# The dt broadcast of a selective scan: two matmuls on 24 rows of their own row tiles, behind one wait

## The chip, the cores and the metric

One Trainium2 chip, all 8 cores. The batch of 64 sequences is split over them, 8 sequences a core, and no core talks to another. The metric is the device time of the slowest core in microseconds. Engines are named TensorE (PE in the profile; PEld is its weight load), VectorE (DVE), ScalarE (ACT), GpSimd (POOL) and SyncE (SP).

## The reference, cut to what matters

A small language-model tower: an embedding of 64 columns projected to 256, a layer norm, a state-space block with residuals, and a feed-forward block with a low-rank product term. The part around the change is the scan of the state-space block, over 256 positions, with D = 256 channels and N = 64 states:

```python
A = -jnp.exp(A_log)
dt = jax.nn.softplus(jnp.einsum('bsd,ed->bse', x_conv, W_dt) + b_dt)
Bm = jnp.einsum('bsd,nd->bsn', x_conv, W_B)
Cm = jnp.einsum('bsd,nd->bsn', x_conv, W_C)

def step(h, inp):
    dt_t, xc_t, B_t, C_t = inp
    A_bar = jnp.exp(A * dt_t[..., None])
    h = A_bar * h + xc_t[..., None] * B_t[:, None, :]
    y_t = jnp.einsum('bdn,bn->bd', h, C_t) + xc_t * Dp
    return (h, y_t)
...
y = jnp.swapaxes(ys, 0, 1) * jax.nn.silu(z)
y = jnp.einsum('bsd,ed->bse', y, W_out)
...
h = jnp.einsum('bsd,hd->bsh', x, W1) + scale * jnp.einsum('bsd,bhd->bsh', x, m1) + b1
h = jax.nn.gelu(h, approximate=False)
out = jnp.einsum('bsh,oh->bso', h, W2) + scale * jnp.einsum('bsh,boh->bso', h, m2) + b2
```

## The kernel before, in words

**State.** A core's 8 sequences are four groups of two; the 128 partitions are two sequences times 64 states. The groups are split into two halves (`HALVES`), e = 0 and 1, and a half's state is a tile of 128 partitions by 2 groups x 256 channels = 512 columns.

**One scan step** T needs, for each half e:
- the dt broadcast: `scan_dt` (L1313 to L1326) spreads dt of the step over the 64 states, by a matmul of a 0/1 matrix `SEL` with the row buffer `RM`, into the PSUM bank `DT[e]`;
- `AR`: ScalarE's exponential of `DT[e]` times A (L850, 128x512);
- `V` = AR times the old state: VectorE (L1072), of whose first half GpSimd does 256 columns (L624);
- `U`: the outer products of x and B, `scan_u` (L1328 to L1338), two matmuls a half over 24 rows of `LS` and `RM`, into the bank `U[e]`;
- `HR` = V + U, the new state (VectorE, L1080);
- `Y`: `scan_y` (L1340 to L1353), four products with C of 32 columns each, added up in one bank.

**The row buffer.** `RM` holds, for each 16 positions, the three bf16 parts of x (nine rows) and of dt (three rows) for each of two sequences: 24 rows (`NROW`). Four such blocks stand at partitions 0, 32, 64 and 96, one for each pair of position half h and state half e (`row_tile`, L346). The other rows are zeroed once and stay zero. `SEL` has ones at the dt rows of the wanted block alone, so a matmul over all 128 rows picks one block.

**Units, steps and the order of the work.** 32 steps are a unit; there are 8. Around the scan steps of unit m, the front end of unit m + 1 (`LATE`: z, dt, B, C, the split into parts) and m + 2 (`EARLY`) and the back end of unit m - 1 (`BACK`: output projection, hidden layer, output) are done in pieces, each at the step number of a unit that the tables at the head of the file give it (L79 to L104). Each engine runs its own instructions in program order. On TensorE a step is U of this step, Y of the step before, the pieces of this step number, and then the dt broadcast of two steps ahead (`LEAD`). Hidden-layer chunks stand at steps 14 to 19, 21 and 22; z at step 4, the output projection at 5 and 7, the dt product at 7 and 8; the output layer at steps 26 to 30.

**Waits.** `a_ready` counts the exponentials (two to start with, two a step). Each `DT` bank is single: half e of step T may be written once the exponential of half e of step T - 1 has read it. `h_done` counts new states: U of a half waits until HR of the step before has read its bank. The rows of the next unit are written to memory by SyncE after GpSimd's last part (step 25, L406) and read back (L415), and the first dt broadcast of a unit waits for them (`rl_loaded`, at step 30 of the unit before).

Of the kernel before, what the change touches and what calls it, by code (L numbers as in the profile page):

```python
# [15 lines left out]
HALVES = 2  # L16
PH = G // HALVES

T2, Q = 2, 16
# [18 lines left out]
NROW = NB * NROWB  # L38
# [75 lines left out]
def build(nc, idx, table, proj, win, wdtb, wc2, wout, w1, w2, lng, lnb, convw, convb, alog,  # L114
          dp, bdt, b1, b2, scale, ident, sel, own, half, maskq, xs, bs, out):
    ctx = ExitStack()
    with ctx:
        def sb(name, shape, dt=F32):
            return ctx.enter_context(nc.sbuf_tensor(name, shape, dt))

        def sem(name):
            return ctx.enter_context(nc.semaphore(name))
# [22 lines left out]
        SEL = sb("SEL", [128, T2 * HALVES, 128], BF16)  # L145
# [34 lines left out]
        RM = sb("RM", [128, 2, PH, Q, D], BF16)  # L180
# [53 lines left out]
        dt_ready = sem("dt_ready")  # L234
        u_ready = sem("u_ready")
        a_ready = sem("a_ready")
# [44 lines left out]
        def rl_count(n):  # L281

            return (n // 2 + 1) * (READS * 16)
# [62 lines left out]
        def row_tile(h, e):  # L346

            return 32 * (HALVES * h + e)
# [772 lines left out]
        def _(pe):  # L1121
            mm = nc.tensor.matmul
# [190 lines left out]
            def scan_dt(T):  # L1313

                n, local = divmod(T, TU)
                par = n % 2
                if T == 0:
                    nc.tensor.sem_inc(dt_ready, HALVES)
                    return
                if local == 0:  # L1320
                    for h in range(T2):
                        pe.wait_ge(rl_loaded[par][h], rl_count(n))
                for e in range(HALVES):
                    pe.wait_ge(a_ready, HALVES * T + e + 1)
                    mm(DT[e][:, :], SEL[:, HALVES * (local // Q) + e, :], RM[:, par, :, local % Q, :],  # L1325
                       start=True, stop=True).then_inc(dt_ready, 1)  # L1326

            def scan_u(m, t):  # L1328

# [41 lines left out]
            for T in range(lead):  # L1371
                scan_dt(T)
            for m in range(UNITS):
                for t in range(TU):
                    if m or t:
                        scan_u(m, t)
                    if t:
                        scan_y(m, t - 1)
                    elif m:
                        scan_y(m - 1, TU - 1)  # L1380
                    if m:
                        for step in BACK.get(t, []):
                            step(m - 1)
                    if m == UNITS - 1:
                        for step in HALF_STEPS.get(t, []):
                            step(m)
                    if m + 1 < UNITS:
                        for step in LATE.get(t, []):
                            step(m + 1)
                    if m + 2 < UNITS:  # L1390
                        for step in EARLY.get(t, []):
                            step(m + 2)
                    for T in range(m * TU + t + lead, min(m * TU + t + 1 + LEAD[t], SEQ)):
                        scan_dt(T)
                    lead = LEAD[t]
# [93 lines left out]
```

## Time and profile before

| | us |
|---|---|
| median of 3 runs | 1006.5 |
| lowest, highest | 1001.87, 1018.22 |
| span of the profiled execution, slowest core | 1007.9 |
| spans of the 8 cores in it | 986.3 to 1007.9 |
| TensorE busy | 807.7 (80%) |
| VectorE busy | 751.0 (75%) |
| ScalarE busy | 515.9 (51%) |
| GpSimd busy | 372.7 (37%) |

The page gives a span for the profiled execution and no time beside it. The scan loop lasts from about 86 to 976 us of this span; before it stands the first front end, behind it the back end of the last half unit. Busy time of TensorE is the time in which a matmul is in the array by the profiler's model; it is no measure of how much of the array is in use. In the rows below, a name like `DT<-RM,SEL` is output and inputs, and "x2" is the number of instructions merged in a row. The number in brackets is the idle time of the engine before it, and after the arrow what ended it.

### The profile page before, as it was taken

What the parts mean: (1) busy time and instruction counts of PE and PEld (TensorE: products, weight loads), DVE (VectorE), ACT (ScalarE), POOL (GpSimd) and SP (SyncE); (2) the same over time, 40 slices, a digit from 0 to 9 for tenths busy, and PEclk for the clock granted to TensorE, in tenths of its full rate; (3) what the DMA queues carried; (4) which work ended last, traced back from release to release, by engine and by line L of the source; (5) the groups of instructions that cost most, each with busy time, mean ns of one, the idle gap of its engine ahead of it and who ended that gap; (6) DMA issues with size and microseconds to landing.
All of it is one profiled execution on the core that took longest, in us unless ns stands there. A gap on an engine that the chain in (4) does not pass through costs nothing. (4 is left out here: it accounts for less than half of the span.)

```text
span 1007.9 us, 15494 instructions; the slowest of 8 cores (986.3 to 1007.9 us)
## 1 busy us (share of the span) xinstructions
PE 807.7 (80%) x5042; PEld 359.4 (36%) x5042; DVE 751.0 (75%) x1325; ACT 515.9 (51%) x849; POOL 372.7 (37%) x490
## 2 busy tenths in 40 slices
PE   1515878397995999699995999598996999688998
PEld 1402312043442433344442433334343433323356
DVE  4125699497995989598895879689695999499961
ACT  1413565174762667265662577265563676254631
POOL 5221164135542364235442355236332364133310
PEclk9657667597997989897797889899697999889999
DMA  5171022500343012501242011601233012600000
GB/s 146 53 115 23 1 72 41 64 2 6 83 60 43 1 50 54 73 12 27 58 61 43 2 44 49 85 11 27 53 57 41 12 48 52 75 11 1 1 12 11
DMA packets 54659, 42.32 MB, mean 42 GB/s; under 512 B 24401, under 2 KB 50098, under 8 KB 52786
## 3 DMA queue, kind: packets, MB, share of 16 engines
q1 hardware_dynamic: 52194, 36.60, 20.8%
q10 hardware_dynamic: 1872, 4.20, 1.3%
q8 instruction: 40, 0.66, 0.3%
q0 software_dynamic: 512, 0.53, 0.3%
q14 instruction: 41, 0.34, 0.1%
HBM read 21.85 MB, written 19.40 MB: 41 GB/s over the span
## 5 line engine op out<-in xcount | busy, mean ns | idle before, releaser
L850 ACT ACTIVATE AR<-DT,ACOL 128x512 f32<-128x512 f32 x510 | 322.4, 686 | 386.7 <-PE DT L1325 384.5
L1080 DVE TENSOR_TENSOR HR<-V,U 128x512 f32<-128x512 f32 x512 | 327.0, 678 | 183.2 <-PE U L1336 163.5
L624 POOL TENSOR_TENSOR V<-AR,HR 128x256 f32<-128x256 f32 x255 | 193.1, 757 | 493.4 <-DVE HR L1080 410.9
L1072 DVE TENSOR_TENSOR V<-AR,HR 128x256 f32<-128x256 f32 x510 | 332.7, 691 | 0.0
L1325 PE MATMUL DT<-RM,SEL 128*128 128x512 bf16 x510 | 175.1, 422 | 79.5 <-issue 74.5
L1336 PE MATMUL U<-RM,LS 24*128 24x256 bf16 x1024 | 147.3, 293 | 68.8 <-DVE HR L1080 44.6
L1352 PE MATMUL Y<-HR,CS 128*32 128x256 f32 x2048 | 181.6, 430 | 0.9 <-DVE HR L1080 0.9
L1336 PEld LDWEIGHTS U<-RM,LS 24*128 24x128 bf16 x1024 | 41.1, 94 | 216.8 <-DVE HR L1080 127.6
L1325 PEld LDWEIGHTS DT<-RM,SEL 128*128 128x128 bf16 x510 | 41.8, 101 | 168.5 <-issue 118.7
L1296 PE MATMUL BA<-W,HH 128*128 128x256 f32 x240 | 65.6, 409 | 0.0
L1352 PEld LDWEIGHTS Y<-HR,CS 128*32 128x32 f32 x2048 | 42.0, 113 | 63.1 <-issue 61.7
L1296 PEld LDWEIGHTS BA<-W,HH 128*128 128x128 f32 x240 | 43.9, 198 | 21.9 <-issue 16.6
L1271 PE MATMUL BA<-YT,W 128*128 128x256 f32 x112 | 36.6, 455 | 0.0
L1271 PE MATMUL FB<-YT,W 128*128 128x256 f32 x112 | 35.9, 449 | 0.0
L973 DVE SCALAR_TENSOR_TENSOR CV<-XM,CONVW,CV 128x256 f32<-128x256 f32 x48 | 24.7, 554 | 8.0 <-ACT CV L717 8.0
L524 POOL TENSOR_TENSOR PK<-PK,HI 128x384 f32<-128x384 f32 (+1 forms) x32 | 29.2, 930 | 1.7 <-ACT HI L783 1.5
L538 POOL TENSOR_TENSOR LO<-PK,MID 128x384 bf16<-128x384 f32 (+1 forms) x32 | 27.9, 882 | 0.7 <-ACT MID L790 0.7
L850 ACT ACT_TABLE_LOAD x21 | 26.9, 1283 | 0.4
L1271 PEld LDWEIGHTS FB<-YT,W 128*128 128x128 f32 x112 | 21.5, 213 | 15.6 <-issue 12.7
L1271 PEld LDWEIGHTS BA<-YT,W 128*128 128x128 f32 x112 | 21.4, 212 | 14.8 <-issue 10.3
L498 POOL TENSOR_TENSOR CV<-XA,CV 128x256 f32<-128x256 f32 x16 | 14.7, 939 | 31.0 <-DVE CV L982 26.3
L1179 PE MATMUL FB<-WDTB,XCT 128*128 128x256 f32 x64 | 20.4, 447 | 4.4 <-ACT XCT L726 4.4
(151 smaller groups left out, 796.2 us busy)
## 6 DMA issues: line engine op xcount, KB each, us to landing
RM<-rows_x SPq DMA_DIRECT2D x64, 192.0 KB
LS<-rows_b SPq DMA_DIRECT2D x64, 72.0 KB
rows_x<-HI SPq DMA_DIRECT2D x16, 192.0 KB, 2.3
rows_x<-MID SPq DMA_DIRECT2D x16, 192.0 KB, 2.3
rows_x<-LO SPq DMA_DIRECT2D x16, 192.0 KB, 2.3
W<-in_w ACTq DMA_DIRECT2D x2, 1024.0 KB, 9.5
rows_b<-HI SPq DMA_DIRECT2D x16, 96.0 KB, 2.1
rows_b<-MID SPq DMA_DIRECT2D x16, 96.0 KB, 2.2
```

Source lines behind the costliest of these rows:

```text
L524: last = tt(PK[:, cols], PK[:, cols], HI[:, cols], ALU.subtract)
L538: last = tt(LO[:, cols], PK[:, cols], MID[:, cols], ALU.subtract)
L624: tt(V[:, 0, cols], AR[:, t % A_RING, 0, cols], HR[:, (t - 1) % H_RING, 0, cols], ALU.mult).then_inc(v_pool_done, 1)
L850: f(AR[:, t % A_RING, e], DT[e][:, :], ACT.Exp, scale=ACOL[:, 0:1]).then_inc(a_ready, 1)
L973: last = stt(CV[part % 2][:, k], XM[:, k, :, at:at + TU], CONVW[:, k, at:at + 1], CV[1 - part % 2][:, k], ALU.mult, ALU.add)
L1072: tt(V[:, e, cols], AR[:, t % A_RING, e, cols], HR[:, (t - 1) % H_RING, e, cols], ALU.mult).then_inc(v_done, 1)
L1080: tt(HR[:, t % H_RING, e], V[:, e], U[e][:, :], ALU.add).then_inc(h_done, 1)
L1271: mm(dst, W1[:, k, col:col + 128], tile(v).HNT[:, k, toks(v)], start=(k == 0), stop=False)
L1296: mm(dst, HH[:, k, h * 128:(h + 1) * 128], W2[:, k, :], start=(k == 0), stop=False)
L1325: mm(DT[e][:, :], SEL[:, HALVES * (local // Q) + e, :], RM[:, par, :, local % Q, :], start=True, stop=True).then_inc(dt_ready, 1)
L1336: last = mm(U[e][:, g * D:(g + 1) * D], LS[rows, par, g, t % Q, :], RM[rows, par, g, t % Q, :], start=True, stop=True, tile_position=(row, 0))
L1352: last = mm(Y[32 * g:32 * g + 32, h * D:(h + 1) * D], CS[:, t // QT % 2, t % QT, g, :], HR[:, t % H_RING, g // PH, g % PH * D:(g % PH + 1) ...
```

## The change

Both halves' dt broadcasts are made from the 24 rows of their own block, at that block's row tile of the array, where before the matmul went over all 128 rows. And the wait for the exponential of the same half, ahead of each matmul, becomes one wait for both halves' exponentials ahead of the two. The matmuls write the same banks with the same 512 columns, in the same place of TensorE's order; the values are the same, since the rows left out met zeros of `SEL`.

```diff
@@ -1320,10 +1320,12 @@
                 if local == 0:
                     for h in range(T2):
                         pe.wait_ge(rl_loaded[par][h], rl_count(n))
+                pe.wait_ge(a_ready, HALVES * (T + 1))
                 for e in range(HALVES):
-                    pe.wait_ge(a_ready, HALVES * T + e + 1)
-                    mm(DT[e][:, :], SEL[:, HALVES * (local // Q) + e, :], RM[:, par, :, local % Q, :],
-                       start=True, stop=True).then_inc(dt_ready, 1)
+                    row = row_tile(local // Q, e)
+                    rows = slice(row, row + NROW)
+                    mm(DT[e][:, :], SEL[rows, HALVES * (local // Q) + e, :], RM[rows, par, :, local % Q, :],
+                       start=True, stop=True, tile_position=(row, 0)).then_inc(dt_ready, 1)
```

`row_tile(h, e)` is `32 * (HALVES * h + e)`, so the two halves of a step stand on two different row tiles: 0 and 32 in a unit's first 16 steps, 64 and 96 in its last 16. `scan_u` uses the same tiles for the same halves.

## Rows read from the trace of the kernel before

**Rows 1.** The page: clock slices; lines as line engine op, out<-in, busy, mean ns.

```profile
PEclk9657667597997989897797889899697999889999
...
L1080 DVE TENSOR_TENSOR HR<-V,U 128x512 f32<-128x512 f32 x512 | 327.0, 678 | 183.2 <-PE U L1336 163.5
...
L1072 DVE TENSOR_TENSOR V<-AR,HR 128x256 f32<-128x256 f32 x510 | 332.7, 691 | 0.0
```

**Rows 2.** Waits of the whole program: who <- for whom: us in total, times, longest.

```profile
ACT AR L850 <- PE DT L1325: 384.5, 177, 21.8
...
DVE HR L1080 <- PE U L1336: 163.5, 64, 21.8
...
PE DT L1325 <- issue: 74.5, 7, 14.6
```

**Rows 3.** The same waits from 203 to 975 us.

```profile
DVE HR L1080 <- PE U L1336: 117.0, 57, 11.9
```

**Rows 4.** Timeline: start us, us, engine, line, what [idle before]; unit 4, step 30.

```profile
627.34 0.79 SPq L406 DMA_DIRECT2D rows_x<-LO  x2
...
655.89 1.01 PE L1325 MATMUL DT<-RM,SEL 128*128 128x512 bf16 x2 [10.83 <-issue]
```

**Rows 5.** TensorE's timeline, a hidden-layer step of unit 5, full clock.

```profile
725.19 0.60 PE L1325 MATMUL DT<-RM,SEL 128*128 128x512 bf16 x2
...
728.31 0.60 PE L1325 MATMUL DT<-RM,SEL 128*128 128x512 bf16 x2
...
728.85 0.39 PE L1336 MATMUL U<-RM,LS 24*128 24x256 bf16 x4
```

**Rows 6.** TensorE's timeline, a hidden-layer step of unit 5, half clock.

```profile
705.79 1.03 PE L1325 MATMUL DT<-RM,SEL 128*128 128x512 bf16 x2
...
706.76 0.61 PE L1336 MATMUL U<-RM,LS 24*128 24x256 bf16 x4
...
711.47 1.03 PE L1325 MATMUL DT<-RM,SEL 128*128 128x512 bf16 x2
```

**Rows 7.** HR's waits for U around steps 14 to 23, units 1 to 7.

```profile
DVE HR L1080 <- PE U L1336: 2.9, 2, 2.7
...
DVE HR L1080 <- PE U L1336: 2.4, 2, 2.2
...
DVE HR L1080 <- PE U L1336: 3.3, 3, 2.9
...
DVE HR L1080 <- PE U L1336: 2.5, 3, 1.8
...
DVE HR L1080 <- PE U L1336: 9.1, 7, 3.2
...
DVE HR L1080 <- PE U L1336: 0.2, 1, 0.2
...
DVE HR L1080 <- PE U L1336: 3.3, 6, 0.9
```

**Rows 8.** Timelines of ScalarE and TensorE, unit 4, steps 22 to 24.

```profile
621.37 3.82 ACT L850 ACTIVATE AR<-DT,ACOL 128x512 f32<-128x512 f32 x6
...
623.50 0.39 PE L1325 MATMUL DT<-RM,SEL 128*128 128x512 bf16 x1 [0.42 <-ACT AR L850]
```

**Rows 9.** Windows: us, busy (x) of PE, PEld, DVE, ACT, POOL, PEclk, DMA; unit 6.

```profile
782.60:786.00 3.40, 2.79 (x23) 0.83 (x26) 3.40 (x6) 3.26 (x6) 1.90 (x3) 1.00 0.00 0
```

**Rows 10.** TensorE's timeline, unit 6, steps 3 and 4.

```profile
784.96 0.39 PE L1336 MATMUL U<-RM,LS 24*128 24x256 bf16 x2 [0.32 <-DVE HR L1080]
...
786.80 3.28 PE L1179 MATMUL FA<-WIN,XNT 128*128 128x256 f32 x8
```

**Rows 11.** TensorE's timeline, unit 2, step 4.

```profile
331.09 1.99 PE L1179 MATMUL FA<-WIN,XNT 128*128 128x256 f32 x8
```

**Rows 12.** HR's waits from 572 to 582 us, unit 4, steps 8 to 10.

```profile
DVE HR L1080 <- PE U L1336: 2.8, 1, 2.8
```

**Rows 13.** HR's waits from 956 to 976 us, the last steps of unit 7.

```profile
DVE HR L1080 <- PE U L1336: 4.1, 5, 1.1
```
## The prediction

> **What bounds the kernel now.** I read the views in the order in which a lost microsecond has to be traced: the clock slices, who waited for whom, then TensorE's timeline at the places where something waits.
>
> The scan is a loop of 256 steps. VectorE runs V and HR in program order, (327.0 + 332.7) / 256 = 2.6 us a step [rows 1], and idles in the loop only in front of HR. So whatever moves the end has to change a wait in front of HR, or the fixed parts around the loop. The waits of the whole program put 163.5 us of that idle time down to U, in 64 waits [rows 2]. From 203 to 975 us (units 1 to 7) it is 117.0 us in 57 waits [rows 3].
>
> Six of these 57 are not TensorE's fault. At step 30 of a unit the first dt broadcast of the next unit needs rows that go out to memory and back. In unit 4 SyncE issues the last part at 627.34, and the broadcast starts at 655.89 after 10.83 us of idle TensorE [rows 4]; that is 28.5 us of transfers. TensorE reaches its wait about 11 us early, so time gained or lost in steps 26 to 30 of units 0 to 6 only makes this wait longer or shorter. The seven such waits hold 74.5 us on TensorE [rows 2]. Six times about 11 us off the 117.0 leaves some 50 us in 51 waits, in which TensorE is late. That is what a cheaper dt broadcast can attack.
>
> **The clock.** The slices show the granted clock between 5 and 9 tenths all through [rows 1]; the levels under these means are 1.2 and 2.4 GHz. One step of the hidden layer, from a dt pair to the next, takes 728.31 - 725.19 = 3.12 us at the full level [rows 5] and 711.47 - 705.79 = 5.68 us at the half level [rows 6]. VectorE's 2.6 us lie below both. In unit 5, where the clock stayed at the half level over three hidden-layer steps, HR waited 9.1 us for U in 7 waits; the same stretch cost the other units 2.9, 2.4, 3.3, 2.5, 0.2 and 3.3 us [rows 7]. So the clock, not the amount of matmul work, sets most of what TensorE costs.
>
> **The change, part by part.**
>
> *The pair side by side.* Two 128-row dt matmuls of 512 columns take 0.60 us, while U's four matmuls, with the same 1024 columns in two row tiles, take 0.39 [rows 5]. The difference, 0.21 us, is one matmul's stream; at the half level it is 1.03 - 0.61 = 0.42 us [rows 6]. From dt's start to U's start it is 0.54 us now [rows 5], of which some 0.11 is neither stream. If that went too, the pair would save 0.32. The Trainium skill, TensorEngine Tiling, Key Properties, says that changing the tiling mode drains the engine; by it that 0.11 is a switch which the change only moves from behind the dt pair to ahead of it in steps with full-array work, and the saving is 0.21. I take 0.21 from the rows: the pair keeps its fixed part in the steps that are late. In 51 waits this returns at most 51 x 0.21 = 10.7 us, 16.3 with 0.32. Some waits are shorter than that, and some lie in steps 26 to 30, so I take 7.
>
> *The single wait.* The first half now also waits for the second exponential of the step before. Nothing is behind it but its own partner, which waited for that anyway, so U comes no later. What is queued on ScalarE is later: its next exponential can only start once the pair is written. Where ScalarE has slack this is hidden, as two exponentials and a broadcast (3.82 / 3 + 0.39 = 1.66 us [rows 8]) are under VectorE's 2.6. Where it catches up it is not: at step 23 of a unit it runs six exponentials back to back in 3.82 us, and TensorE waits 0.42 us for the first of the last two [rows 8]. There one bubble of 0.39 us, less 0.21 for the pair, stands in the path: +0.2 to +0.4 in each of 7 units, I take +2. The bounds are 0 (it is hidden behind TensorE) and +5 (two bubbles each).
>
> *What fills the array.* This is the part I give most weight. In light steps TensorE does U (24 rows), Y (32 columns a tile) and the dt pair, and the pair is the one piece that fills 128 rows and 128 columns. The change leaves 24 rows of it. What did the engine do before the clock fell? In unit 6, in the 3.40 us up to 786.0, it was busy for 2.79, with a wait of 0.32 before U, and yet the clock fell, and the z products behind, at the half level, took 3.28 us [rows 9, 10]. In unit 2 the same steps kept the clock, and the z products took 1.99 [rows 11]. So light steps stand at the edge even with full-array pairs. The same goes for steps 8 to 10: three of units 1 to 6 (1, 3 and 4) lose the clock there, and in unit 4 it costs HR 2.8 us [rows 12]. And in unit 5 the clock stayed down through three dense steps (dt pair, U, Y and six matmuls without a wait), so getting it back is at an edge too [rows 6]. With thinner pairs I expect the clock to fall in every unit where now it falls in some, and to come back later. The price, from the rows at either level:
> - Hidden layer, steps 14 to 19. Every unit from 1 to 7 goes like unit 5. Its 9.1 us, less 3.5 pairs x 0.42 = 1.5, is 7.6; seven times that is 53. Now these stretches hold 2.9 + 2.4 + 3.3 + 2.5 + 9.1 + 0.2 + 3.3 = 23.7 [rows 7]. Net +29.
> - Steps 20 to 22, which run at full clock now: about half of a cold step's surplus over VectorE (5.26 - 3.12 = 2.1) in each of 7 units, +7.
> - Steps 8 to 10: three more units lose 2.8 - 0.4 each, three and unit 0 get their pairs cheaper, +5.
> - Steps 2 to 7 (z, output projection, dt): the surplus 3.28 - 1.99 = 1.3 in six units [rows 10, 11], +8.
> - The end of unit 7, with no transfer to hide it, waits 4.1 us now [rows 13]; I add 3.
>
> The sum of the clock's part is +52. Its bounds are 0 (the clock does not care) and the second rival below.
>
> **Sum.** -7 + 2 + 52 = +47. The profiled execution has a span of 1007.9 us, the page gives no time beside it, and the median of the three runs is 1006.5, so the two differ by 1.4 us. 1006.5 + 47 is 1053.5; against the profiled span it is 1055. I say **1055**.
>
> **Rivals.**
> 1. *The clock stays as it is* (not slower). Then only the saving and the single wait are left: 1006.5 - 7 + 2 = 1001.5; with the largest saving 1006.5 - 16 = 990. It decides itself at the light steps: if the clock is kept up by matmuls following each other, whatever part of the array they fill, U, Y and the narrow pair will do. Against it: 2.79 busy of 3.40 us did not hold it [rows 9]. For it: the surrounding steps are dense and wait little. The Trainium skill, TensorE: Matmul & The Clock Gate, in its table on why this matters for kernels, puts throughput drops down to idle gaps between bursts of matmuls; by that rule this rival would come true. The fall at 786.0, with no wait over 0.32 us just ahead of it, does not agree. Chance 0.17.
> 2. *The clock does not come back in the hidden layer at all.* Then eight such steps in each of 7 units take 5.26 instead of 3.12 us, +17 each. That is 7 x 17 = 120 in place of 29 + 7, about 1006.5 + 131 = 1138. For it: unit 5 shows three dense steps in a row that did not bring it back. Against it: the fourth did, and the steps with eight full matmuls do not depend on the pair. Chance 0.08.
> 3. *The single wait starves ScalarE* in more steps than the one I found, while the clock changes little: a bubble of 0.39 in every step would be visible only where VectorE waits; at the 51 late waits it would be 51 x 0.39 = 20, so 1006.5 - 7 + 20 = 1019.5. Against it: ScalarE idles 384.5 us until dt is there [rows 2], so it mostly has slack. Chance 0.05.
> 4. *The pair does not run side by side*, its second half following the first as now. Then nothing is saved, but the array is filled no better than in the forecast: 7 us over it, 1062. It belongs to the forecast's range and is in its chance.
>
> **How the numbers follow.** Forecast 0.70 (rival 4 in it), rivals 0.17, 0.08, 0.05. A measurement of this kernel tells about 2% from no change, that is 986 to 1027 us. The forecast's own range is 1025 to 1100: half of the clock's part, and nearly double of it. Within it 0.05 lies inside 2%. Rival 1 lies within 2% with 0.14, and 0.03 of it is a gain over 2% by savings that I have bounded too low. Rival 3 adds 0.04 within 2% and 0.01 slower. So slower 0.74, same 0.23, faster 0.03. The 80% range must leave out no more than 0.2: without rival 1's lower half and rival 2 it is 1003 to 1105.
>
> **What the changed profile would show.** Right: the dt pair's row at about 0.40 us instead of 0.60; the clock slices lower, below 8 tenths on the mean of units 1 to 7; half-level stretches in steps 2 to 7, 8 to 10 and 14 to 19 of nearly every unit, with HR waiting for U some 7 to 8 us in each hidden-layer stretch; transfer waits at step 30 no longer than now. Wrong: the same clock as before with HR's waits for U below 163.5 us (rival 1); a half level through to step 25 (rival 2); ScalarE idle until dt with TensorE waiting for ScalarE in most steps (rival 3). What would make me wrong is above all that row occupancy is nothing to the clock.

## The result and the profile after

The changed kernel takes 1026.2 us (median of 4 runs, 1024.3 to 1026.8), the kernel before 1004.8 in the same comparison. The ratio is 1.020 with a 95% interval of 1.016 to 1.024: slower by some 20 us. The forecast was slower by 47. Runs in which the cores of one die ran slower at a lower clock are left out of the ratios below, which leaves two of four for the changed kernel with filler, three of four for the kernel before with filler, and nine of ten for the kernels with the wait alone and with the 128-row SM product.

The page of the changed kernel: its span, the clock slices, and the lines of HR and of the dt pair (line, engine, operation, busy, mean ns, idle before).

```profile
span 1022.5 us, 15494 instructions; the slowest of 8 cores (1001.0 to 1022.5 us)
...
PEclk9655655568977877887676775867877877856899
...
L1080 DVE TENSOR_TENSOR HR<-V,U 128x512 f32<-128x512 f32 x512 | 327.0, 678 | 189.1 <-PE U L1338 169.6
...
L1327 PE MATMUL DT<-RM,SEL 24*128 24x512 bf16 x510 | 128.1, 476 | 99.7 <-issue 67.4
```

The slices of the clock are lower nearly everywhere than in [rows 1]. On the eight cores the mean granted clock is 0.735 to 0.757; it was 0.853 to 0.879. The dt matmuls now show `24*128 24x512` and 128.1 us of busy time, for 175.1 before, although one of them takes longer (476 against 422 ns), since more of them ran at the half level (0.60 us there, 0.39 at the full one).

Who waited for whom in the changed kernel (us in total, times, longest), answering to [rows 2]:

```profile
ACT AR L850 <- PE DT L1327: 400.8, 187, 22.4
...
DVE HR L1080 <- PE U L1338: 169.6, 86, 22.5
...
PE DT L1327 <- issue: 67.4, 7, 11.9
...
PE DT L1327 <- ACT AR L850: 32.3, 45, 1.5
```

The last of these rows in the kernel before:

```profile
PE DT L1325 <- ACT AR L850: 5.0, 16, 0.6
```

HR waits for U 169.6 us in 86 waits, for 163.5 in 64: more stalls, but hardly more stall. The waits for the transfers (issue, 7 times) shrank from 74.5 to 67.4 us, as a later step 30 meets rows that have landed in the meantime. The last row has grown: TensorE waits 32.3 us for ScalarE ahead of the pair, for 5.0 before.

HR's waits for U around steps 14 to 23 of units 1 to 7, in order, answering to [rows 7] (like those, they take in a wait or two of the neighbouring steps):

```profile
DVE HR L1080 <- PE U L1338: 2.2, 1, 2.2
...
DVE HR L1080 <- PE U L1338: 2.4, 2, 1.5
...
DVE HR L1080 <- PE U L1338: 5.6, 5, 1.8
...
DVE HR L1080 <- PE U L1338: 5.6, 5, 1.8
...
DVE HR L1080 <- PE U L1338: 1.7, 2, 1.0
...
DVE HR L1080 <- PE U L1338: 3.0, 3, 1.8
...
DVE HR L1080 <- PE U L1338: 0.4, 1, 0.4
```

They add up to 20.9 us. Before it was 23.7, and the forecast said 53. Counted by step number and averaged over the eight cores, steps 14 to 23 of units 1 to 7 hold 10.9 us now and 12.5 before. The mid-unit stretch that was to carry most of the loss has none. At the head of the units it is otherwise; these are the waits of the steps up to 7 in units 1 and 4:

```profile
DVE HR L1080 <- PE U L1338: 4.0, 5, 1.5
...
DVE HR L1080 <- PE U L1338: 3.6, 5, 1.5
```

Over units 1 to 6 these stretches hold 14.0 us (the others 1.7, 1.7, 1.7 and 1.3), against some 4 before.

Where the time of a unit goes can be added up from the traces of all eight cores, a step being the time from one HR to the next. Mean of units 1 to 6, in us (the last three kernels are those of the experiments below):

| steps | 0 to 7 | 8 to 13 | 14 to 23 | 24 | 25 to 31 | unit |
|---|---|---|---|---|---|---|
| before | 23.5 | 21.1 | 32.0 | 2.97 | 32.6 | 112.1 |
| changed | 25.7 | 21.2 | 32.3 | 3.40 | 32.3 | 114.9 |
| 24 rows, two waits | 25.3 | 21.1 | 32.6 | 2.60 | 32.1 | 113.6 |
| 128 rows, one wait | 23.4 | 20.1 | 32.7 | 3.54 | 32.9 | 112.5 |
| 64 rows, two waits | 26.8 | 20.5 | 35.2 | 3.07 | 32.8 | 118.4 |

Of the 2.8 us that a unit got longer, 2.2 lie in steps 0 to 7, 0.4 in step 24 and 0.3 in steps 14 to 23. Steps 25 and 27 wait longer too, but the transfer wait behind them is shorter by at least as much.

Why the hidden layer got no slower can be read in TensorE's timeline (start us, us, then what). At the full level, in unit 3:

```profile
490.06 0.69 PE L1272 MATMUL BA<-SM,E 32*128 32x256 f32 x2
...
490.54 0.39 PE L1327 MATMUL DT<-RM,SEL 24*128 24x512 bf16 x2
...
490.77 0.38 PE L1338 MATMUL U<-RM,LS 24*128 24x256 bf16 x4
...
492.71 0.48 PE L1272 MATMUL FB<-SM,E 32*128 32x256 f32 x1
492.80 0.39 PE L1327 MATMUL DT<-RM,SEL 24*128 24x512 bf16 x2
```

From one dt pair to the next it is 2.26 us, where it was 3.12 [rows 5]. This one is a little too short for the step, since the first pair came behind both SM rows (0.48 us after the first) and the second almost beside them (0.09). From one Y to the next, over all cores and all such steps in which TensorE waits for nothing, the usual value is 2.38 us, for 3.12. And at the half level, in the same unit:

```profile
498.47 0.79 PE L1272 MATMUL BA<-SM,E 32*128 32x256 f32 x1
...
498.48 0.60 PE L1327 MATMUL DT<-RM,SEL 24*128 24x512 bf16 x2
...
498.88 0.42 PE L1338 MATMUL U<-RM,LS 24*128 24x256 bf16 x2
...
499.06 0.63 PE L1272 MATMUL BA<-SM,E 32*128 32x256 f32 x1
...
499.62 1.08 PE L1354 MATMUL Y<-HR,CS 128*32 128x256 f32 x8
...
502.64 0.60 PE L1327 MATMUL DT<-RM,SEL 24*128 24x512 bf16 x2
```

From pair to pair 4.16 us, where it was 5.68 [rows 6]. The pair starts 0.01 us after the first SM row (L1272, 32 rows), U's first half 0.40 later, the next SM row after that, and all is out of the way 1.15 us after it began. Before, SM, pair and U stood behind each other there, 2.66 us from SM to Y around the pair of [rows 6]:

```profile
704.64 1.22 PE L1272 MATMUL BA<-SM,E 32*128 32x256 f32 x2
...
707.30 1.08 PE L1352 MATMUL Y<-HR,CS 128*32 128x256 f32 x8
```

The pair did not just become parallel to itself: it joined its neighbours.

### The profile page after: what moved, and what is told of

It reads as the page before. It is cut to its first block and busy times, and to the rows that moved or that the text cites. A ratio compares the mean times of both kernels' runs of the same rounds, so it can differ in the third digit from the quotient of the medians.

```text
span 1022.5 us, 15494 instructions; the slowest of 8 cores (1001.0 to 1022.5 us)
## 1 busy us (share of the span) xinstructions
PE 816.1 (80%) x5042; PEld 377.3 (37%) x5042; DVE 756.5 (74%) x1325; ACT 516.7 (51%) x849; POOL 372.1 (36%) x490
## 3 DMA queue, kind: packets, MB, share of 16 engines
q1 hardware_dynamic: 52194, 36.60, 20.7%
## 5 line engine op out<-in xcount | busy, mean ns | idle before, releaser
L1080 DVE TENSOR_TENSOR HR<-V,U 128x512 f32<-128x512 f32 x512 | 327.0, 678 | 189.1 <-PE U L1338 169.6
L1354 PE MATMUL Y<-HR,CS 128*32 128x256 f32 x2048 | 216.4, 505 | 0.9 <-DVE HR L1080 0.9
L1338 PE MATMUL U<-RM,LS 24*128 24x256 bf16 x1024 | 170.5, 332 | 53.9 <-DVE HR L1080 31.3
L1327 PE MATMUL DT<-RM,SEL 24*128 24x512 bf16 x510 | 128.1, 476 | 99.7 <-issue 67.4
L1338 PEld LDWEIGHTS U<-RM,LS 24*128 24x128 bf16 x1024 | 64.6, 104 | 134.9 <-DVE HR L1080 79.8
L1327 PEld LDWEIGHTS DT<-RM,SEL 24*128 24x128 bf16 x510 | 26.6, 95 | 193.3 <-issue 114.1
L1354 PEld LDWEIGHTS Y<-HR,CS 128*32 128x32 f32 x2048 | 45.5, 123 | 81.0 <-issue 79.6
L1296 PEld LDWEIGHTS BA<-W,HH 128*128 128x128 f32 x240 | 45.8, 206 | 23.5 <-issue 17.4
L1271 PE MATMUL BA<-YT,W 128*128 128x256 f32 x112 | 43.9, 530 | 0.0
L1271 PE MATMUL FB<-YT,W 128*128 128x256 f32 x112 | 42.0, 510 | 0.0
L1271 PEld LDWEIGHTS BA<-YT,W 128*128 128x128 f32 x112 | 25.1, 248 | 18.7 <-issue 15.2
L1170 PE MATMUL FB<-XNT,WIN 128*128 128x256 f32 x64 | 28.9, 602 | 1.2 <-issue 1.2
```

The source lines that it names most:

```text
L1080: tt(HR[:, t % H_RING, e], V[:, e], U[e][:, :], ALU.add).then_inc(h_done, 1)
L1170: last = mm(FB[:, part * TOK:(part + 1) * TOK], WIN[:, k, part * 128:(part + 1) * 128], XNT[:, k, :], start=(k == 0), stop=(k == K2 - 1))
L1271: mm(dst, W1[:, k, col:col + 128], tile(v).HNT[:, k, toks(v)], start=(k == 0), stop=False)
L1296: mm(dst, HH[:, k, h * 128:(h + 1) * 128], W2[:, k, :], start=(k == 0), stop=False)
L1327: mm(DT[e][:, :], SEL[rows, HALVES * (local // Q) + e, :], RM[rows, par, :, local % Q, :], start=True, stop=True, tile_position=(row, 0)). ...
L1338: last = mm(U[e][:, g * D:(g + 1) * D], LS[rows, par, g, t % Q, :], RM[rows, par, g, t % Q, :], start=True, stop=True, tile_position=(row, 0))
```

## The experiments

Each was compared with the kernel before on the same chip. The medians are of 4 to 10 runs.

**Which part costs what.** The two halves of the change, each alone. First the 24-row pair with the waits of before:

```diff
                 for e in range(HALVES):
                     pe.wait_ge(a_ready, HALVES * T + e + 1)
+                    row = row_tile(local // Q, e)
+                    rows = slice(row, row + NROW)
-                    mm(DT[e][:, :], SEL[:, ...], RM[:, par, :, local % Q, :],
-                       start=True, stop=True).then_inc(dt_ready, 1)
+                    mm(DT[e][:, :], SEL[rows, ...], RM[rows, par, :, local % Q, :],
+                       start=True, stop=True, tile_position=(row, 0)).then_inc(dt_ready, 1)
```

> The 24-row dt pair as in the change, but each half waits only for its own half's exponential, as before the change. Theory A (the time goes to the TensorE clock, granted 0.866 on the slowest core before and 0.736 after, because the pair no longer fills the array in the light steps; the merged wait is worth little): about 1022 us, some 2 to 6 below the changed kernel, clock again 0.73 to 0.76. Theory B (the merged wait starves ScalarE, the clock costs little because VectorE covers it): 1004 us or less, with the clock as low as in the changed kernel.

Measured: 1013.6 us, ratio 1.0065 (1.0029 to 1.0101), clock 0.739 to 0.766. Neither theory: the clock is as low as in the changed kernel, but the time lies halfway. Then the wait alone, with the 128-row pair:

```diff
+                pe.wait_ge(a_ready, HALVES * (T + 1))
                 for e in range(HALVES):
-                    pe.wait_ge(a_ready, HALVES * T + e + 1)
                     mm(DT[e][:, :], SEL[:, ...], RM[:, par, :, local % Q, :],
```

> The 128-row dt matmuls of before, but both behind the one merged wait. Theory A: 1006 to 1010 us, clock 0.86 to 0.87, at most 5 us over the kernel before. Theory B: 1020 us or more at the clock of before.

Measured: 1005.5 us, ratio 0.9975 (0.9941 to 1.001), clock 0.857 to 0.883. Theory B falls: the wait by itself costs nothing that the whole time shows. But it is not free at its place. Step 24 takes 3.54 us on every core, for 2.97 before, and what that costs comes back in steps 8 to 13 (20.1 for 21.1 us): HR's stall at step 10 is 0.14 us a unit for 1.14, and the granted clock in that step 0.98 for 0.78. Why the clock held there was not tested. So the two parts do not add up: 24 rows +0.7%, the wait 0, both +2.0%.

Where the wait bites is step 24, at which ScalarE is behind. The table `LEAD` has 3 at steps 23 and 24 where it has 2 elsewhere, so step 23 issues two dt pairs in a row, for the steps two and three ahead, and step 25 none. TensorE's timeline of the changed kernel there (in brackets the idle time before, and what ended it):

```profile
516.45 0.39 PE L1327 MATMUL DT<-RM,SEL 24*128 24x512 bf16 x2 [0.86 <-ACT AR L850]
...
518.19 0.39 PE L1327 MATMUL DT<-RM,SEL 24*128 24x512 bf16 x2 [1.36 <-ACT AR L850]
```

and of the kernel with a wait for each half:

```profile
502.39 0.38 PE L1327 MATMUL DT<-RM,SEL 24*128 24x512 bf16 x1 [0.46 <-ACT AR L850]
...
504.13 0.38 PE L1327 MATMUL DT<-RM,SEL 24*128 24x512 bf16 x1 [0.19 <-ACT AR L850]
```

In the first the pair waits 1.36 us for both exponentials and only then goes out; in the second each half goes out as soon as its bank is free, with waits of 0.19 to 0.46 us. Averaged over the cores, step 24 of units 1 to 6 takes 3.40 us in the first and 2.60 in the second. That is 0.80 us a unit, 5.6 in seven units, of a difference of 12.7 us. Two more kernels split the wait by place:

```diff
+            MERGED_AT = [...]  # the steps but 22, 23, 24; in the second kernel 22, 23, 24 alone
...
-                pe.wait_ge(a_ready, HALVES * (T + 1))
                 for e in range(HALVES):
+                    pe.wait_ge(a_ready, HALVES * (T + 1) if at in MERGED_AT else HALVES * T + e + 1)
```

> The changed kernel, but at steps 22, 23 and 24 each half waits for its own exponential. The merged wait cost 12.7 us between the medians of the two kernels with the 24-row pair everywhere (1026.2 and 1013.6), and their traces show 0.80 us a unit of it at step 24. If the rest of its price is there too, 1012 to 1016 us; if it is spread over the other steps, or lies in where the clock falls, 1018 to 1024.

Measured: 1016.5 us, ratio 1.0074 (1.0028 to 1.0119); the kernel before took 1011.0 there.

> The opposite: the 24-row pair everywhere, a wait for each half everywhere but at steps 22, 23 and 24, where it is merged. If the whole price of the merged wait lies where ScalarE catches up, 1022 to 1028 us; if only the 0.80 us a unit seen at step 24, 1017 to 1021.

Measured: 1020.7 us, ratio 1.0102 (1.0039 to 1.0164). The first time lies between its two expected ranges and the second in its lower one, but the kernel before was 5 us slower here than where the ranges were worked out (1005.7), so the ratios count. By the first, the merged wait at these three steps is worth 1.2% (1.0198 against 1.0074), by the second 0.4% (1.0102 against 1.0065), and the intervals are wide. Both have it there; elsewhere it is worth 0.1% by the first and up to 1% by the second. By these ratios the size is open between 4 and 12 us. The mean of the eight cores' spans scatters less than the slowest core: over the runs it is 1014.9 us with the merged wait everywhere, 1002.3 without it at the three steps, 1011.1 with it there alone, and 999.1 without it. By either pair the three steps are worth 12 to 13 us and all others 3 to 4 (the kernel before differs by up to 3 us between these comparisons, 993.6 to 996.6). The place is shown, and most of the price is there; 5.6 us of it are seen in step 24 itself, the rest in no single step.

**What the filled rows are worth.** The dt matmuls over the 64 rows of their position half, with the waits of before. Both halves stand on the same 64-row tile, so they follow each other as with 128 rows:

```diff
-                    mm(DT[e][:, :], SEL[:, ...], RM[:, par, :, local % Q, :],
-                       start=True, stop=True).then_inc(dt_ready, 1)
+                    row = 64 * (local // Q)
+                    rows = slice(row, row + 64)
+                    mm(DT[e][:, :], SEL[rows, ...], RM[rows, par, :, local % Q, :],
+                       start=True, stop=True, tile_position=(row, 0)).then_inc(dt_ready, 1)
```

> The dt matmuls over the 64 rows of their position half in place of 128 or 24, on a tile of 64 rows, with a wait for each half as before the change: both halves use the same rows, so they follow each other and TensorE streams as long as with 128 rows. Theory A (rows filled): the clock lies between 0.866 with 128 rows and 0.75 with 24, at 0.78 to 0.83, and the time is 1010 to 1030, as nothing is gained by running side by side. Theory E (time streamed): the clock stays at 0.86 and the time at 1003 to 1010.

Measured: 1078.4 us, ratio 1.0705 (1.0641 to 1.0768), clock 0.746 to 0.802. Its span, HR's waits for U, and two rows of TensorE's timeline:

```profile
span 1074.4 us, 15494 instructions; the slowest of 8 cores (1026.2 to 1074.4 us)
...
DVE HR L1080 <- PE U L1338: 226.1, 101, 21.6
...
503.58 1.03 PE L1327 MATMUL DT<-RM,SEL 64*128 64x512 bf16 x2
...
509.25 1.03 PE L1327 MATMUL DT<-RM,SEL 64*128 64x512 bf16 x2
```

The clock fell a little below what theory A expected, and the time is far above its 1010 to 1030. The pair takes as long as before (1.03 us here, [rows 6]), the step at the half level is the same 5.67 us, the waits that the program sets are as before, and the kernel is 72 us slower (56 by the mean of the cores' spans). HR waits 226.1 us for U, for 163.5. This is the price of this kernel's lower clock when no step gets shorter. The +52 of the forecast had the saving in cold steps taken off already (1.5 us a unit in the hidden layer). Against the 24-row pair with the same two waits (1013.6) the 64-row pair is 65 us slower, 50 by the mean of the cores, at a clock that is no lower. In steps 14 to 23 both kernels stand at the half level about as long, 13 and 14 us a unit, and HR waits 5.1 us a unit there with 64 rows and 2.2 with 24. The difference is what the shorter steps are worth.

TensorE is busy for 911.6 us of this span and idle for 163, where it was idle for 200 before. So more idle time is not what took the clock down.

**Filled rows or streaming time?** The changed kernel with its 24-row pair issued twice in a row:

```diff
                 pe.wait_ge(a_ready, HALVES * (T + 1))
-                for e in range(HALVES):
+                for last in (False, True):
+                    for e in range(HALVES):
...
-                       start=True, stop=True, tile_position=(row, 0)).then_inc(dt_ready, 1)
+                                  start=True, stop=True, tile_position=(row, 0))
+                        if last:
+                            made.then_inc(dt_ready, 1)
```

> The changed kernel with the 24-row pair issued twice in a row into the same banks, so that the pair keeps TensorE as long as the 128-row pair did (0.60 us) while it fills 24 rows a half. Theory A (what holds the clock is how much of the array is filled): the clock stays where the change has it, 0.73 to 0.77, and the time is 1028 to 1045. Theory E (what holds the clock is how long TensorE is streaming): the clock comes back to 0.84 or more, and the time to 1008 to 1018.

Measured: 1040.0 us, ratio 1.0321 (1.0292 to 1.035). The slowest core's span and clock, and four narrow matmuls at the full level:

```profile
core 1: 1041.4 us, clock 0.744
...
481.08 0.60 PE L1328 MATMUL DT<-RM,SEL 24*128 24x512 bf16 x4
```

They keep TensorE for 0.60 us, as the 128-row pair did, and the clock is 0.744 to 0.771 all the same. So it is not TensorE's busy time that holds the clock here. The Trainium skill, TensorE: Matmul & The Clock Gate, in its table on why this matters for kernels, puts throughput drops down to idle gaps between bursts of matmuls. By that rule this kernel and, more plainly, the 64-row one would have kept the clock of the kernel before; the runs disagree.

**Who runs beside whom.** The changed kernel with the SM product over 128 rows, 96 of them zeros:

```diff
-        SM = sb("SM", [LORA_ROWS, TOK])
+        SM = sb("SM", [128, TOK])
...
-        E1 = sb("E1", [LORA_ROWS, H])
+        E1 = sb("E1", [128, H])
...  # SM is zeroed once; VectorE still writes its first 32 rows alone
-                    c.done(mm(dst, E1[:, col:col + 128], tile(v).SM[:, toks(v)], start=False, stop=True))
+                    rows = slice(0, 128 if v < UNITS - 1 else LORA_ROWS)
+                    c.done(mm(dst, E1[rows, col:col + 128], tile(v).SM[rows, toks(v)], start=False, stop=True))
```

> The changed kernel, but with the SM product of the hidden layer (L1272) over 128 rows, of which 96 are zeros, in place of 32. Theory C (the pair's own saving is small, and what made a hidden-layer step 4.2 us at the half clock in place of 5.7 is that pair, U and SM product all stand on row tiles and run side by side): the pair starts only after the SM products, the group SM + pair + U takes 2.0 us or more at the half clock in place of 1.15, a half-clock step 4.9 to 5.3 us. The time is 1028 to 1045 unless the fuller array brings the clock back. Theory D (the saving comes from the pair and U alone, as they share a mode): the step stays at 4.2 to 4.4 us and the time at 1024 to 1028.

Measured: 1008.3 us, ratio 1.0015 (0.9984 to 1.0046), clock 0.758 to 0.785. A step of it at the full level:

```profile
479.51 0.39 PE L1328 MATMUL DT<-RM,SEL 24*128 24x512 bf16 x2
...
481.58 0.59 PE L1273 MATMUL BA<-SM,E 128*128 128x256 f32 x2
...
482.11 0.39 PE L1328 MATMUL DT<-RM,SEL 24*128 24x512 bf16 x2
```

The pair comes 0.53 us after the SM rows instead of beside them, and the step takes 2.60 us, for 2.38 with the 32-row SM: theory C, at the full level. The 0.52 from 3.12 to 2.60 are not all the narrow pair's. Between pair and U it saves 0.31 (0.23 us for 0.54); the other 0.21 lie ahead of it, where SM now has the form of the product before it (0.96 us from that product to SM for 1.06, and 0.53 from SM to the pair for 0.62). Joining SM is worth the 0.22 from 2.60 to 2.38. Yet the time is 18 us below the changed kernel's. The expected loss is more than paid back by the clock: averaged over the cores, it stands at 0.92 to 1.00 in steps 16 to 24 of units 1 to 6, for 0.70 to 0.93. The edit also makes SM stream on its own instead of beside the pair, so it adds time in the array as well as rows. Time alone did less: with the 24-row pair issued twice the mean clock of the eight cores rose from 0.744 to 0.759, here to 0.775.

**Narrow only where it pays.** The 24-row pair at the hidden-layer steps alone, with the merged wait there, and then with a wait for each half:

```diff
+            NARROW_AT = [14, 15, 16, 17, 18, 19, 21, 22]
...
+                narrow = at in NARROW_AT
                 for e in range(HALVES):
+                    if narrow:
+                        ...  # 24 rows at row_tile(local // Q, e)
+                    else:
+                        ...  # 128 rows
```

> The 24-row pair with the merged wait only at steps 14 to 19, 21 and 22 of a unit, where a hidden-layer chunk stands ahead of it; at all other steps the pair is as before. Theory A, with its second half (in these steps the pair, U and the 32-row SM product run side by side, so a step takes 4.2 us in place of 5.7 at the half clock): the clock falls where it fell before, about 0.84 to 0.87, HR's waits for U at steps 14 to 23 shrink from some 3.4 us a unit to about 1, time 985 to 998 us. Theory B: 1010 to 1015, as half of the merged waits that lie in catch-up stretches remain.

Measured: 996.0 us, ratio 0.9896 (0.9833 to 0.9959), clock 0.834 to 0.859.

> The 24-row pair only at steps 14 to 19, 21 and 22, now with a wait for each half everywhere. If the merged wait costs only where ScalarE is behind (step 24, whose pairs are issued at 22 and 23), this is 0 to 4 us below the same kernel with the merged wait (996.0), 992 to 996. If the merged wait is needed for the pair to run side by side, 996 to 1000.

Measured: 994.3 us, ratio 0.9892 (0.9837 to 0.9948). The same within the interval. The other way round, narrow everywhere but in the light steps:

```diff
-            NARROW_AT = [14, 15, 16, 17, 18, 19, 21, 22]
+            NARROW_AT = [0, 1, 4, 5, 7, 8, 9, 11, 14, 15, 16, 17, 18, 19, 21, 22, 26, 27, 28, 29, 30]
```

> The 24-row pair with the merged wait at all steps but the light ones (2, 3, 6, 10, 12, 13, 20, 23, 24, 25, 31), where the pair is as before. Theory A: the clock is held in the light steps as before, 0.83 to 0.87, and all dense steps have the cheaper pair: 983 to 998 us. If a clock that has fallen is also won back later for want of full-array pairs in the dense steps, it stands at 0.78 to 0.82 and the time at 1000 to 1012. Theory B: 1015 us or more.

Measured: 999.0 us, ratio 0.9929 (0.9902 to 0.9955), clock 0.795 to 0.831. Between its two cases: part of the clock is held. The stalls sit at step 10, 1.97 us a unit against 1.14 before, behind the narrow pairs of steps 7 to 9.

**More filler.** The changed kernel, with a 128-row matmul ahead of each 24-row one in the light steps:

```diff
+            FILL_AT = [2, 3, 6, 8, 9, 10, 11, 12, 13, 20, 24]
...
+                    if at in FILL_AT:
+                        mm(DT[e][:, :], SEL[:, ...], RM[:, par, :, local % Q, :], start=True, stop=True)
                     mm(DT[e][:, :], SEL[rows, ...], RM[rows, par, :, local % Q, :],
```

> The changed kernel, and at the light steps (2, 3, 6, 8 to 13, 20, 24) each 24-row dt matmul has a 128-row matmul of the same product ahead of it in the same bank: only more work for TensorE, nothing taken away. Theory A (the clock falls in the light steps for want of a filled array): the clock rises from 0.74 to 0.84 or more and the kernel gets faster than the changed one by 15 to 35 us, 990 to 1010 us. If the clock were not the cause of the slowdown, the additional 0.4 to 0.8 us in 11 steps of a unit would leave it at 1026 or above.

Measured: 1039.9 us, ratio 1.0361 (1.0288 to 1.0434), clock 0.766 to 0.800. The expectation failed. Two windows of it (us; busy and count of TensorE, its weight loads, VectorE, ScalarE, GpSimd; granted clock; DMA), the first half of unit 7 and that of unit 3:

```profile
905.00:957.00 52.00, 49.94 (x234) 14.17 (x226) 37.82 (x67) 19.37 (x31) 15.12 (x21) 0.53 0.02 6
...
442.00:481.00 39.00, 37.44 (x268) 17.06 (x268) 37.45 (x68) 27.36 (x47) 17.36 (x24) 1.00 0.03 10
```

In unit 3 the filler holds the full level (1.00), as expected, and averaged over the cores and units 1 to 6 a unit takes 113.8 us for the changed kernel's 114.9. In unit 7 the clock is at 0.53: at the half level a filled light step takes 3.58 us, longer than VectorE's 2.6, so TensorE becomes the bound in steps where it had slack, and the level is not won back. Averaged over the cores, unit 7 takes 105.6 us instead of 91.9, and unit 0 118.7 instead of 112.0. A filler holds a clock that is there; it is dear where it is not.

With the 128-row pair issued twice in the light steps, in the kernel with narrow pairs only in the hidden layer:

```diff
+            TWICE_AT = [2, 3, 6, 8, 9, 10, 11, 12, 13, 20, 24]
...
-                        mm(DT[e][:, :], SEL[:, ...], RM[:, par, :, local % Q, :], start=True, stop=True)
+                        for _ in range(1 + (at in TWICE_AT)):
+                            last = mm(DT[e][:, :], SEL[:, ...], RM[:, par, :, local % Q, :],
+                                      start=True, stop=True)
```

> As the 24-row pair at steps 14 to 19, 21 and 22 with a wait for each half, and at the light steps 2, 3, 6, 8 to 13, 20 and 24 each 128-row dt matmul issued twice. Theory A: the fuller array holds the clock in the light steps, 0.87 to 0.92, the stalls at steps 10 and 15 to 16 go, and the time is 980 to 993. Theory E gives the same clock. If TensorE's time in the light steps is not free, 996 to 1005.

Measured: 983.9 us, ratio 0.9801 (0.9756 to 0.9846), clock 0.867 to 0.886. And the same filler in the kernel before, without a narrow pair:

```diff
-            NARROW_AT = [14, 15, 16, 17, 18, 19, 21, 22]
+            NARROW_AT = []
```

> The kernel before, with each 128-row dt matmul issued twice at the light steps 2, 3, 6, 8 to 13, 20 and 24 and no 24-row pair anywhere. Theory A: the clock rises from 0.866 to 0.89 or more, and the stalls of the cold steps (10, 15, 16) go: 990 to 1000 us. The rest of the 22 us by which the version with filler and the 24-row pair in the hidden-layer steps lies under the kernel before is then that pair's. If the filler only helps where the pair is narrow, 1004 to 1010.

Measured: 989.5 us, ratio 0.9825 (0.9774 to 0.9876), clock 0.892 to 0.902. A kernel that only does more work is 1.8% faster than the one before. The narrow pair adds little on top (0.9801 with it, and the intervals overlap), though without filler it was worth 1.1%: both remove stalls of the hidden layer (HR's waits in steps 14 to 23 are 0.2 us a unit with filler alone, for 1.6). The last one joins all: narrow pairs in the hidden layer, filler at steps 2, 3, 6, 8, 9, 11, 12, 20 and 24, and the SM product over 128 rows:

```diff
-            TWICE_AT = [2, 3, 6, 8, 9, 10, 11, 12, 13, 20, 24]
+            TWICE_AT = [2, 3, 6, 8, 9, 11, 12, 20, 24]
...
-        SM = sb("SM", [LORA_ROWS, TOK])
+        SM = sb("SM", [128, TOK])
```

> The 24-row pair in the hidden-layer steps, twice the 128-row matmul at the light steps 2, 3, 6, 8, 9, 11, 12, 20 and 24, single at 10 and 13, and the SM product over 128 rows. Against 983.9 us without the last two: the stalls at steps 20 and 21 (0.45 and 0.27 us a unit) and 0.3 us at step 10 go, so 976 to 983 us with the clock at 0.88 to 0.91. If the lost overlap of pair and SM product (2.60 in place of 2.26 us a step at full clock) weighs more than the clock, 984 to 990.

Measured: 981.2 us (979.7 to 982.1), ratio 0.9753 (0.9714 to 0.9793), clock 0.873 to 0.889. Of all kernels here it is the fastest, 25 us below the one before. Its span, clock slices and HR's waits for U:

```profile
span 980.3 us, 15783 instructions; the slowest of 8 cores (963.9 to 980.3 us)
...
PEclk9656775589897999979997999889997999889999
...
DVE HR L1080 <- PE U L1349: 138.4, 36, 21.8
```

HR waits in 36 places instead of 64 [rows 2], and most of the 138.4 us are the transfers and the start. As expected the stalls at steps 20 and 21 are gone (0.03 us a unit); the one at step 10 stayed at 0.40.

## Why the prediction was wrong

The direction held, and so did the mechanism that it gives most weight: fewer filled rows, a lower clock, a slower kernel. The clock fell from 0.853 to 0.736 on the slowest core. The size did not hold: +47 forecast, +20 measured. That this lies inside the range of 1025 to 1100 is luck in part, at its very end, for the term that was to carry most of the loss came out near nothing and other places lost more. The step that failed is the hidden-layer term, +29 and +7, in two of its sizes: what the narrow pair saves in a step at the half level, and that every unit goes like unit 5. Step by step:

- **The pair side by side.** It was priced at one matmul's stream, 0.21 us at the full level and 0.42 at the half, and a hidden-layer step at the half level therefore at 5.26 us. The trace has 4.16: a saving of 1.5, three and a half times the term. At the full level it is 0.74 instead of 0.21. The working looked at the pair and at U, but not at what stands ahead of them. The SM product has 32 rows, and the prediction never looked at its tile. With narrow pairs, SM, pair and U are all on row tiles and overlap. Behind an SM of 128 rows the pair itself saves 0.31. That too is above 0.21: from pair to U it is 0.23 us instead of 0.54, so the 0.11 beyond the two streams went away.
- **Every unit like unit 5.** Steps 14 to 23 stood at the half level for 20.5 us in unit 5 of the profiled core; averaged over the eight cores and units 1 to 6 it was 4.2 us before, and the change made it 13.4. The clock does stay down there (0.60 to 0.85 in steps 14 to 18, for 0.84 to 0.98), but not as long as in the one unit that the price was read from.
- **Hidden layer, +29 and +7.** Both sizes stand in this sum, and here is the whole of the overshoot, and more. HR's waits in steps 14 to 23 were to be 7.6 us a unit. With 64 rows, where the time at the half level is the same (12.9 us a unit) and no step is shorter, they are 5.1; with the changed kernel they are 1.8, for 1.6 before. So of the 9.1 us of unit 5 some 4 went because the clock came back sooner, and another 3.3 because the steps got shorter, where 1.5 had been taken off. On the profiled core it is 20.9 us for 23.7. One wait of 2.7 us in those 23.7, in unit 1, belongs to step 13, and the core of the rows had more waits than most: 20.7 us in steps 14 to 23, the mean of the eight is 12.5.
- **The drain.** I followed the Trainium skill, TensorEngine Tiling (Array Packing), Key Properties, where it says that changing the tiling mode drains the engine, to a switch that the change only moves, and took 0.21. The rule itself fits the trace: 3.12 us with five changes of tile form in a step (Y, hidden product, SM, pair, U, and Y again), 2.60 with three. Of the 0.52 between them 0.21 are stream, and each of the two changes that went shows as 0.10 to 0.11 us at its place; the last 0.1 us stands between SM and pair, over a change that stayed. The move was misjudged: in the hidden-layer steps the pair's two neighbours were narrow already, so both its changes went and no new one came.
- **Steps 2 to 7, +8.** HR's waits on the profiled core grew by about 10 us, steps 0 and 1 with them (14.0 for some 4), and by 11.5 on the mean of the cores (16.5 for 5.0). The mechanism, and nearly the size. At step 5, behind z, they grew by 0.8 us a unit, as forecast. More of it, 1.5 us a unit, is in steps 1 to 3, for which the sum had no term; there the granted clock is 0.52 to 0.79 for 0.96 to 1.00.
- **Steps 8 to 10, +5.** Measured: 0.2 us a unit over the three steps, and nothing at step 10 (3.61 us for 3.60 on average over the cores), though the granted clock in step 8 fell from 0.99 to 0.84.
- **The end of unit 7, +3.** Measured: nothing. The unit takes 91.9 us for 92.2 on average over the cores.
- **The clock's part as a whole, +52.** The 64-row kernel puts a clock of 0.746 to 0.802 at +72 when no step gets shorter (56 by the mean of the cores). That is no proof of the +52, since it lies elsewhere: the 64-row kernel loses 3.2 us a unit in steps 14 to 23, 3.3 in steps 0 to 7, and 12 in unit 7. From run to run the medians go +72 to 64 rows, -65 to 24 rows, +13 to the merged wait; by the mean of the cores 56, -50 and +16. These are the differences between four kernels and add up to the whole by construction.
- **The single wait, +2.** With 128 rows the whole time shows 0, though step 24 is 0.57 us longer, 4 us in seven units and inside the bounds of 0 to 5. With the narrow pair it is the difference of 1013.6 and 1026.2, outside them. The place was right (step 24), and a bubble there is 0.8 us a unit rather than 0.2 to 0.4, because at that place two pairs in a row each wait for two exponentials (1.36 us for the second). Why the merged wait costs more beside the narrow pair than this step shows stays open.
- **Rival 1**, the clock as it is, fell at once by the slices. **Rival 2**, a clock that does not come back, holds in none of units 1 to 6 as a whole, though units 3 and 4 of the profiled core come near it (27 and 30 of 36 and 38 us of steps 14 to 23 at the half level, for 13.4 of some 32 on average). **Rival 3** fell by the wait alone at 0.9975. **Rival 4** fell by the rows: both halves start together.

There are two things to learn. A matmul that becomes narrow changes what it can overlap with on both sides. Both neighbours' rows must be looked up before it is priced; I used the row behind and not the one ahead. And the dearest stretch of the slowest core is no measure of what every unit and every core will pay.

## What to carry to other kernels

Before a matmul is cut to fewer rows, ask what it was good for while it was wide. In light stretches matmuls over all rows, even with zero rows or done twice, can be what keeps TensorE's clock, and here they are worth more than the time they take: 1.8% from pure repetition. Cut rows where TensorE is the late engine and the neighbours stand on row tiles as well, and leave them full where it has slack. And a wait merged over two banks costs nothing visible while the producer is ahead; look at the places where it is behind.

## What the runs showed of the hardware

- In these kernels the granted clock follows how many rows of the array the matmuls fill, and not how long TensorE is busy: with the same 0.60 us for the pair, the clock of the eight cores was 0.853 to 0.879 with 128 rows, 0.746 to 0.802 with 64, and 0.744 to 0.771 with 24 rows issued twice. The 64-row kernel had less idle time on TensorE than the kernel before (163 us for 200). Columns were not varied.
- Rows of zeros count: SM over 128 rows instead of 32 raised the clock from 0.735 to 0.757 up to 0.758 to 0.785, and the time fell by 18 us, though here SM's time in the array grew as well. More 128-row matmuls of the same product in the light steps raised it from 0.853 to 0.879 up to 0.892 to 0.902.
- A steady stream does not by itself bring the clock back: in unit 4 of the changed kernel's slowest core TensorE was busy without a pause from 615 to 634 us, in hidden-layer steps with 24-row pairs, and the granted clock was 0.50 all through.
- A 24-row matmul in bf16 on one pair of row tiles ran beside a 32-row matmul in fp32 on another: the pair started 0.01 us after SM (rows 64 and 96 for the pair, SM from row 0). At the half level SM, pair and U took 1.15 us together, for 2.66 before.
- A change of tile form costs some 0.1 us at the full level: from pair to U it is 0.54 us over a change and 0.23 without one, where 0.21 of the 0.31 between them is stream, and from the hidden product to SM 1.06 and 0.96. That it is a drain and not something else was not tested apart.
